# First items of a mixture of experts: order of silu's table, the router's softmax and its VectorE steps

**Profiler page.** The page is one execution under the profiler, slowest core; times in us unless marked ns, Lnnn a source line. Parts: engine busy times, 40 slices in busy tenths (PEclk is TensorE's granted clock), DMA queues, the critical chain, the costliest instruction groups (busy, mean ns, idle before and its releaser), DMA issues.

```text
span 450.5 us, 6871 instructions
## 1 busy us (share of the span) xinstructions
PE 424.8 (94%) x2416; PEld 296.0 (66%) x2416; DVE 357.8 (79%) x754; ACT 254.4 (56%) x794; POOL 25.7 (6%) x35
## 2 busy tenths in 40 slices
PE   8999999989999999999999999998987799878787
PEld 3454356868885757677575775865664799837386
DVE  5889999758888698788999989976888979567731
ACT  3478887876527868848986677572113552231150
POOL 0000000000300001001001010100100101000000
PEclk9999999999999999999999999999999989999699
DMA  8565200451002016966338572891749939230000
GB/s 304 202 252 225 95 0 19 170 211 49 1 1 93 1 51 149 260 196 119 111 74 186 117 140 68 185 337 73 140 85 352 368 125 244 53 118 2 1 1 23
DMA packets 14047, 58.57 MB, mean 130 GB/s; under 512 B 1792, under 2 KB 2496, under 8 KB 12480
## 3 DMA queue, kind: packets, MB, share of 16 engines
q1 hardware_dynamic: 10992, 41.66, 25.2%
q0 software_dynamic: 3024, 16.52, 18.7%
HBM read 41.40 MB, written 0.26 MB: 92 GB/s over the span
## 4 chain that ended last, share of the span: by engine, by line
PE 82%; DVE 11%; ACT 3%; issue 2%; DMA 1%; SPq 0%; DVEq 0%; ACTq 0%
PE PS L458 12%; PE PS L431 10%; PE PS L1759 9%; PE PS L433 9%; PE PS L432 9%; PE PS L1788 3%; PE PS L478 3%; PE PS L1101 3%; PE PS L1228 2%; PE PS L505 2%; PE PS L1774 2%; PE PS L1083 2%; PE PS L467 2%; DMA raw_dt.float<-in_wk_nat 1%; PE PS L537 1%
## 5 line engine op out<-in xcount | busy, mean ns | idle before, releaser
L579 ACT ACTIVATE sq_dt.float<-PS 128x128 bf16<-128x128 f32 x256 | 67.1, 278 | 33.3 <-PE PS L433 26.9
L458 PE MATMUL PS<-s_dt.float,ctx_ring_dt.float 128*128 128x512 f32 x128 | 57.7, 593 | 1.3 <-DVE px_dt.float L813 1.3
L431 PE MATMUL PS<-wkc_dt.float32r,ctx_hi_dt.float32r 128*128 128x512 f32 x128 | 53.6, 419 | 0.4
L579 ACT ACTIVATION_READ_ACCUMULATOR sq_dt.float<-PS 128x1 f32 x256 | 53.4, 209 | 0.0
L433 PE MATMUL PS<-wkc_dt.float32r,ctxT_ring_dt.float32r 128*128 128x512 f32 x128 | 50.3, 393 | 0.0
L432 PE MATMUL PS<-wkT_dt.float32r,ctx_hi_dt.float32r 128*128 128x512 f32 x128 | 50.2, 392 | 0.0
L1759 PE MATMUL PS<-wch_dt.float,xs_dt.float 128*128 128x512 f32 x96 | 42.0, 592 | 0.0
L458 PEld LDWEIGHTS PS<-s_dt.float,ctx_ring_dt.float 128*128 128x128 f32 x128 | 23.6, 190 | 25.0 <-issue 23.0
L656 ACT ACTIVATE luttmp_dt.float<-low_bit_dt.float,vec_dt.float,small_dt.float 128x1536 f32<-128x1536 uint8 x24 | 38.5, 1654 | 2.0 <-DMA lutw_dt.float<-luttmp_dt.float 2.0
L663 DVE SCALAR_TENSOR_TENSOR luttmp_dt.float<-idx_dt.float,luttmp_dt.float 128x1536 f32<-128x1536 uint8 x21 | 36.4, 1749 | 0.0
L431 PEld LDWEIGHTS PS<-wkc_dt.float32r,ctx_hi_dt.float32r 128*128 128x128 f32 x128 | 24.0, 188 | 12.2 <-ACT sq_dt.float L579 7.7
(11 more groups left out here) (308 smaller groups left out, 860.9 us busy)
## 6 DMA issues: line engine op xcount, KB each, us to landing
lutw_dt.float<-luttmp_dt.float POOLq DMA_DIRECT2D x21, 768.0 KB, 6.5
wch_dt.float<-in_chunks SPq DMA_DIRECT2D x6, 1024.0 KB, 6.2
ctxT_ring_dt.float<-in_ctxT SPq DMA_DIRECT2D x8, 512.0 KB, 3.4
ctx_ring_dt.float<-in_ctx SPq DMA_DIRECT2D x8, 512.0 KB, 3.7
keysT_dt.float<-in_ctxT SPq DMA_DIRECT2D x8, 512.0 KB, 7.2
keys_dt.float<-in_ctx SPq DMA_DIRECT2D x8, 512.0 KB, 7.6
luttmp_dt.float<-in_idx SPq DMA_DIRECT2D x3, 768.0 KB, 5.8
zu_dt.float<-in_wproj SPq DMA_DIRECT2D x1, 2048.0 KB, 7.3
```

The lines of the kernel that those rows point to most:

```text
L431: nc.tensor.matmul(o, x_hi, hi[:, c, :], start=c == 0, stop=False)
L458: last = nc.tensor.matmul(bank(5 + c), keysr[k][:, t, c * 128:c * 128 + 128], sS[k][:, t, :], start=t == 0, stop=t == KT - 1)
L579: last = nc.scalar.activation(sq[:, (4 * hf + g) * D:(4 * hf + g + 1) * D], bank(hf)[:, g * D:(g + 1) * D], ACT.Square, accum_out=ssq[:, k ...
```

**Starting point.**

| | before |
|---|---|
| median of 3 runs | 452.89 us (452.75 to 457.3) |
| profiled execution, own time | 451.98 us |
| its span | 450.5 us |
| TensorE matmul busy | 424.8 us (94%) |
| VectorE busy | 357.8 us (79%) |
| ScalarE busy | 254.4 us (56%) |
| GpSimd busy | 25.7 us (6%) |
| mean granted clock | 0.989 |
| share of TensorE in the chain that ended last | 82% |

**Reference program.**

```
router_logits = einsum('bsh,he->bse', hidden, Wr)          # 8 experts
topk_logits, selected = top_k(router_logits, 2)
router_probs = softmax(topk_logits)                         # softmax of two
for e in range(8):
    w_e = where(selected == e, router_probs, 0).sum(-1, keepdims=True)
    g = clip(silu(hidden @ Wg[e]), -7, 7)
    u = hidden @ Wu[e]
    out = out + ((g * u) @ Wd[e]) * w_e
```

**Modification.** Silu's table is loaded right behind the norm's square root. The softmax of two is made from tanh of half the difference d of the logits: the weights are 0.5 - 0.5 tanh(d/2) and 0.5 + 0.5 tanh(d/2); the steps of one addition, one reciprocal and one product are replaced by two linear steps. ScalarE takes the tanh behind silu of item 1. VectorE's router steps are cut into four pieces (logits; best of rank 0; best of rank 1; weights) that stand ahead of item 0's activation, behind item 1's, and behind the low part of expert 3. The down product of item 1 no longer waits for the weights, and GpSimd's mask work waits for the gate of item 3 instead of that of item 1.

```diff
--- before.py
+++ after.py
@@ -953,8 +953,8 @@
             "first_ready", "x_ready", "turned", "hT_ready", "diag_d", "hpad_zero"))
         ssm_p, conv_ready, ssm_x, soft_in, soft_out, decay, hm_ready, ssm_out_full = (sem(n) for n in (
             "ssm_p", "conv_ready", "ssm_x", "soft_in", "soft_out", "decay", "hm_ready", "ssm_out_full"))
-        route_full, gap_ready, gap_exp, gu_full, silu_ready, act_ready, down_full, moe_added = (sem(n) for n in (
-            "route_full", "gap_ready", "gap_exp", "gu_full", "silu_ready", "act_ready", "down_full", "moe_added"))
+        route_full, gap_ready, gap_tanh, gu_full, silu_ready, act_ready, down_full, moe_added = (sem(n) for n in (
+            "route_full", "gap_ready", "gap_tanh", "gu_full", "silu_ready", "act_ready", "down_full", "moe_added"))
         mask_ready, sc_full, sc_shift, sc_exp, pt_full, pt_ready, read_full = (sem(n) for n in (
             "mask_ready", "sc_full", "sc_shift", "sc_exp", "pt_full", "pt_ready", "read_full"))
         qkv_full, rot_ready, v_ready, rsc_full, rsc_shift, rsc_exp, rp_ready, rmix_full, oT_ready, wo_full = (
@@ -1093,7 +1093,7 @@
                 e, halves = ITEMS[n]
                 k = n % 2
                 pe.wait_ge(act_ready, n + 1)
-                if n:
+                if n > 1:
                     pe.wait_ge(moe_added, n)
                 o = bank(4 + k, TT, C)
                 for j in halves:
@@ -1291,13 +1291,11 @@
             hi_of_experts(0)
             hi_of_experts(1)
             act_rstd(act, step, TT, 8)
+            nc.scalar.preload_act_table(ACT.Silu)
             for j in range(TT):
                 t = slice(128 * j, 128 * j + 128)
                 act.wait_ge(hT_ready, 2 + j)
                 nc.scalar.activation(hT_hi[:, :, t], hT[:, :, t], ACT.Copy).then_inc(hT_hi_ready, 1)
-            act.wait_ge(gap_ready, 1)
-            nc.scalar.activation(gate2[:, 0, :], gate2[:, 1, :], ACT.Exp).then_inc(gap_exp, 1)
-
             def silu(n):
                 k, t = n % 2, tokens(ITEMS[n][1])
                 act.wait_ge(gu_full, 2 * n + 1)
@@ -1305,13 +1303,15 @@
                     act.wait_ge(act_ready, same_place(n) + 1)
                 nc.scalar.activation(sg[k][:, :, t], bank(gate_bank(n), CT, T)[:, :, t], ACT.Silu).then_inc(silu_ready, 1)
 
-            nc.scalar.preload_act_table(ACT.Silu)
             for n in range(len(ITEMS)):
                 silu(n)
                 if n + 2 < NE - 2:
                     hi_of_experts(n + 2)
                 if 1 <= n <= 3:
                     leaf(act, LUTN // 2 - 1, n - 1)
+                if n == 1:
+                    act.wait_ge(gap_ready, 1)
+                    nc.scalar.activation(gate2[:, 0, :], gate2[:, 1, :], ACT.Tanh, scale=0.5).then_inc(gap_tanh, 1)
             nc.scalar.preload_act_table_set("natural_log_exp_and_others")
 
             def half_rstd(k, j):
@@ -1379,7 +1379,7 @@
             add_terms(pool, LUT_STEPS)
             pool.wait_ge(ld_w["mask"], 16 * B)
             pool.wait_ge(proj_out, 2)
-            pool.wait_ge(gu_full, 3)
+            pool.wait_ge(gu_full, 7)
             step(nc.gpsimd.tensor_copy(mask, mask_u8))
             nc.gpsimd.tensor_scalar(negm, mask, -1.0, 1e30, ALU.add, ALU.mult).then_inc(mask_ready, 1)
             add_terms(pool, LUT_STEPS + 1)
@@ -1470,15 +1470,17 @@
                 dve.wait_ge(hT_hi_ready, 1 + j)
                 nc.vector.tensor_tensor(hT_lo[:, :, t], hT[:, :, t], hT_hi[:, :, t], ALU.subtract).then_inc(hT_split, 1)
             lo_of_experts(1)
-            dve.wait_ge(route_full, 1)
-            iota = const("iota")[:, 0:NE].unsqueeze(1).broadcast_to([128, TT, NE])
-            step(nc.vector.tensor_scalar(iota8, iota, float(NE), None, ALU.add))
-            step(nc.vector.tensor_copy(logit, bank(7, TT, NE)))
 
             def over(a):
                 return a.unsqueeze(2).broadcast_to([128, TT, NE])
 
-            for k in range(2):
+            def route_logits():
+                dve.wait_ge(route_full, 1)
+                iota = const("iota")[:, 0:NE].unsqueeze(1).broadcast_to([128, TT, NE])
+                step(nc.vector.tensor_scalar(iota8, iota, float(NE), None, ALU.add))
+                step(nc.vector.tensor_copy(logit, bank(7, TT, NE)))
+
+            def route_best(k):
                 step(nc.vector.tensor_reduce(top[:, k, :], logit, AX, ALU.max))
                 step(nc.vector.tensor_tensor(eq, logit, over(top[:, k, :]), ALU.is_equal))
                 step(nc.vector.scalar_tensor_tensor(cand, eq, -float(NE), iota8, ALU.mult, ALU.add))
@@ -1486,14 +1488,17 @@
                 step(nc.vector.tensor_tensor(oh[k], cand, over(best[:, k, :]), ALU.is_equal))
                 if k == 0:
                     step(nc.vector.scalar_tensor_tensor(logit, oh[k], -3.0e38, logit, ALU.mult, ALU.add))
-            nc.vector.tensor_tensor(gate2[:, 1, :], top[:, 1, :], top[:, 0, :], ALU.subtract).then_inc(gap_ready, 1)
-            dve.wait_ge(gap_exp, 1)
-            step(nc.vector.tensor_scalar(gate2[:, 1, :], gate2[:, 0, :], 1.0, None, ALU.add))
-            step(nc.vector.reciprocal(prob[:, 0, :], gate2[:, 1, :]))
-            step(nc.vector.tensor_tensor(prob[:, 1, :], prob[:, 0, :], gate2[:, 0, :], ALU.mult))
-            step(nc.vector.tensor_tensor(mixw, oh[0], over(prob[:, 0, :]), ALU.mult))
-            step(nc.vector.tensor_tensor(mixt, oh[1], over(prob[:, 1, :]), ALU.mult))
-            nc.vector.tensor_tensor(mixw, mixw, mixt, ALU.add).then_inc(moe_added, 1)
+                else:
+                    nc.vector.tensor_tensor(gate2[:, 1, :], top[:, 1, :], top[:, 0, :], ALU.subtract).then_inc(gap_ready, 1)
+
+            def route_weights():
+
+                dve.wait_ge(gap_tanh, 1)
+                nc.vector.tensor_scalar(prob[:, 0, :], gate2[:, 0, :], -0.5, 0.5, ALU.mult, ALU.add)
+                step(nc.vector.tensor_scalar(prob[:, 1, :], gate2[:, 0, :], 0.5, 0.5, ALU.mult, ALU.add))
+                nc.vector.tensor_tensor(mixw, oh[0], over(prob[:, 0, :]), ALU.mult)
+                step(nc.vector.tensor_tensor(mixt, oh[1], over(prob[:, 1, :]), ALU.mult))
+                nc.vector.tensor_tensor(mixw, mixw, mixt, ALU.add).then_inc(moe_added, 1)
 
             def activate(n):
                 k, t = n % 2, tokens(ITEMS[n][1])
@@ -1533,10 +1538,14 @@
                 dve.wait_ge(turned, 2 * k - 1 + j)
                 nc.vector.tensor_copy(hT[:, :, 128 * j:128 * j + 128], bank(TURNED[k, j], CT, 128)).then_inc(hT_ready, 1)
 
+            route_logits()
+            route_best(0)
             activate(0)
             lo_of_experts(2)
             activate(1)
+            route_best(1)
             lo_of_experts(3)
+            route_weights()
             add_expert(0)
             for n in range(2, 7):
                 activate(n)
```

**Outcome.** New time over old: 0.9951, so close to no change.

| | before | after |
|---|---|---|
| median of 19 runs | 452.89 us (450.95 to 457.3) | 451.1 us (448.38 to 452.61) |
| ratio, 95% interval | | 0.9951 (0.993 to 0.9972) |
| profiled execution, own time | 451.98 us | 450.19 us |
| its span | 450.5 us | 448.7 us |
| mean granted clock | 0.989 | 0.989 |

The change makes the kernel faster by 0.5%, about 2 us: about half of the 4.0 us that were forecast. 451.1 us lies 0.5 us above the range.

What follows compares the result with a forecast made beforehand. TensorE, waiting once, was taken to bound the kernel where the change acts. The second down product 4.06 us earlier, less 0.1 us for GpSimd's mask work, gave 452.89 - 4.0 = 448.9 us, range 447.6 to 450.6.

Steps and rivals of the forecast that it cites:

- TensorE's one wait: At the first down product: TensorE idles 2.17 us because the first activation reaches it late.
- silu's table load: On ScalarE, behind the router's exponential: the 1.28 us load starts late and so delays the first activation.
- 0.1 us off for GpSimd's mask work: At the fourth item: mask work may hold longer VectorE steps by up to 2 us; 0.1 us taken off the gain.
- So the idle time goes, and the half clock with it: At the first down product: 2.17 us of idle time goes, and the product's 3.33 us at half clock ends too.
- the rest of the kernel shifts as a whole: After the second down product: TensorE stays busy, so everything later moves earlier by 4.0 us.
- gain of 4.06 us: At the second down product: it starts at 361.15 instead of 365.21, 4.06 us earlier.
- way to a slower kernel: In ScalarE's order between items 1 and 2: late tanh stops TensorE in two items, about 456 us; slower by over 1%: 0.04.

**Why the prediction was wrong in size, and right in direction.**

The stage, below, is the stretch from the addition of the state-space layer's output to `x` to the start of the last three down products.

**What bounded the stage.** The prediction said that TensorE's one wait, 2.17 us at the first down product, bounded the change's part of the kernel, and that the product starts two microseconds too late. That held: after the change the activation that it needs is done at 356.20 us and the product starts at 358.07 without a wait. It also said that silu's table load, started behind the router's exponential, made the activation late. Only partly: in the trace before, silu was done at 356.68, while VectorE came to the clip at 357.49, behind two router steps that took 1.02 and 0.90 us beside GpSimd's mask work where others take 0.17. The late silu stood only behind that: had the two steps been short, it would have held the clip until 356.68, 0.8 us less (an estimate from these rows). With the table load moved and the tanh put in alone, the wait fell to 1.03 us and the product started 1.14 us sooner (13.76 to 12.62 us into the stage); with the mask work later as well 0.87 us more (to 11.75); with the router's steps spread too, 0.30 us more (to 11.45). The spreading gave that back by the sixth item, since it put VectorE's work later: with the steps in one block the stage took 41.50 us, with them spread 41.54. By the times the two aren't told apart for certain: means of 451.5 us (22 executions) and 450.7 (29), with 0.8 us of the difference going with a granted clock of 0.9885 and 0.9902.

**The collision moved along.** The prediction took 0.1 us off for GpSimd's mask work at its new place and said that it may hold VectorE by up to 2 us. It held it by 1.67 us (2.58 instead of 1.75, 1.26 instead of 0.42), and the sixth down product came 3.83 us behind the fifth instead of 3.51. With the mask work moved behind item 8 the two steps were short, the 3.51 us came back, and the way from the first down product to the end of the stage fell from 30.09 to 29.67 us: 0.4 us lost, 0.3 more than taken off. It took both parts of the change to lose it: with the mask work at the same place but the router's steps in one block, the clip took 1.26 us as well and the 3.51 us stayed. The Trainium skill, page "SBUF — State Buffer", section "Who interferes with whom", says that VectorE and GpSimd share a pair of ports under an exclusive lock, and that a VectorE instruction with two SBUF inputs contends with a GpSimd instruction that reads SBUF. The trace before agrees: a cast on GpSimd runs from 355.36 to 356.40, and a VectorE step with two such inputs starts at 355.40 and ends only at 356.42.

**The step that failed: "So the idle time goes, and the half clock with it", with "the rest of the kernel shifts as a whole".** The gain of 4.06 us was read off the starts of the second down product, 365.21 before and 361.15 forecast. 2.17 us of it are the wait. 0.16 us are a slip: 365.21 is that product's start in the chain that ended last, while the timeline, from which the other start was taken, has 365.05. The other 1.73 us are the half clock behind the wait. Their size is right: with seven matmuls of no use in the wait the product ran at full clock and the stage fell from 45.16 to 43.50 us, 1.66 us. But the rest of the kernel did not keep them. In the profiled execution of the changed kernel the clock was at 0.51 and 0.63 of full speed from 94 to 98 us, in code that the change doesn't touch, and the kernel lost 1.57 us there. The stage was 3.62 us shorter, the span 1.8. With the wait filled by matmuls a half clock stood at 394 to 398 us instead and took 1.2 us, and the span was no shorter (451.3 against 450.5). In eleven traces of this kernel and its variants a half clock stood each time at exactly one of four places ahead of 416 us (near 94, 350, 360 and 394 us), so with one place gone it was seen at another.

The times say the same. The kernel before took 452.5 us in the mean (58 executions), the changed kernel 450.7 (29): 1.8 us less (95% interval 1.1 to 2.5). The mean granted clock rose from 0.9886 to 0.9902, that is 0.0016 x 450 = 0.7 us less lost to half clock (0.2 to 1.3), not 1.66. Even that is not tied to the wait: the kernel with the router's steps in one block has next to nothing of the wait either (0.15 us), and its mean clock was 0.9885 (22 executions), that of the kernel before.

**The main cause of the measured outcome.** The gain is the wait of 2.17 us at the first down product, which is gone. At full clock the first down product starts 13.76 - 11.45 = 2.31 us sooner, 0.35 us of it are lost until the end of the stage, and 43.50 - 41.54 = 1.96 us remain. The gain fell short of the 4.0 us because the half clock that the one trace of before happened to show behind the wait came back only in part (0.7 us of 1.66 by the mean clock, none with the steps in one block), and because not every execution of the kernel before has the wait. In two further traces of it the half clock fell on the first gate and up products; TensorE was then so late that it didn't wait at all, and the stage took 42.76 us, less than the 43.08 of the changed kernel with the half clock at the same place. In such an execution the change gains nothing in this stage. So the mean gain should lie below 1.96 us at equal clock, and it does: 1.8 us less the 0.7 us of clock leave 1.1 us (0.6 to 1.6), and the kernel with the steps in one block gains 1.0 us (0.6 to 1.5) in the same way.

**What stays open.** How often each place gets the half clock isn't known from so few traces, so the 1.1 us isn't worked out from them as a weighted mean. Why the mean clock of the changed kernel came out 0.7 us better is open too: a difference in its last 35 us, where the traces differ most, would show in the same way. Half clock there makes spans differ by up to 3 us: the kernel with the mask work later was 2.3 us ahead of the first trace of before at 424 us and 0.7 us behind it at 432. The parts of the change can't be told from each other by time alone, with intervals of 1.4 to 1.8 us to each side; their shares rest on one trace each, at full clock.

On the clock, the Trainium skill, page "TensorE: Matmul & The Clock Gate", section "Part 1: The HAM clock gate", says that the activity monitor's window is free-running, and that the point of transition to full clock therefore varies with where in the window the first matmul lands. The traces here show a like scatter for a fall of the clock in the middle of a kernel: the same kernel had its half clock from 359 us once and from 351 or 352 us twice.

**The other side.** The prediction's way to a slower kernel was that the tanh between items 1 and 2 would hold up ScalarE and VectorE. It didn't: VectorE had the difference of the logits ready at 360.48, and the tanh ran at 360.85 for 0.18 us, right behind ScalarE's own work.

**What to carry to other kernels.**

When a trace shows half clock behind a wait, count the wait, and count the half clock only if further traces of the same kernel show it at the same place; here 1.7 us of a forecast of 4 hung on that. Before a step is moved to make room, look at what the row says held its engine last: two router steps beside GpSimd took 1.9 us where 0.35 were needed, and keeping the two engines apart gained 0.87 us at the first down product, while spreading the steps over the items gained nothing in the stage. Work of a second engine that collides should be put where the first is idle, not merely later.

**What the runs showed of the hardware.**

A stretch of half clock on TensorE cost 1.2 to 1.7 us: 1.57 near 94 us, about 1.5 on the first gate and up products of the changed kernel (12.97 us into the stage instead of 11.45), 1.66 behind the wait, 1.2 near 394 us. The stops of TensorE ahead of it were not alike: the longest in the 8 us before was 0.81 us near 94 us, 1.04 for the first gate and up products, 1.22 near 394 us, and 2.17 in the wait.

Half clock can hide a wait. With the first gate and up products at 1.2 GHz the stage of the kernel before took 42.76 us, less than the 43.50 us that it took at full clock with matmuls in the wait, as GpSimd's mask work then started later (11.89 us into the stage instead of 10.35) and missed the router's steps. So a slower TensorE in one place made the stage 0.74 us shorter.

A table load of ScalarE took 1.28 us, and the silu behind it began at once (load from 354.79 to 356.07, silu at 356.08). Tanh ran with silu's table loaded and no second load.
